# Local attention: the minimum of negated scaled scores as the exponentials' bias, a wait for each exponential, and another place for the split of the output weights

### What does this kernel compute?

```python
def _L0_attn_b_ref(x, wq, wk, wv, wo):          # 32 query heads, 8 key/value heads, HEAD_DIM 128
    q = _rope((x @ wq).reshape(B, S, 32, 128), pos)
    k = _rope((x @ wk).reshape(B, S, 8, 128), pos)
    v = (x @ wv).reshape(B, S, 8, 128)
    scores = jnp.einsum('bqhgd,bshd->bhgqs', qg, k) * 128 ** -0.5
    allowed = (j <= i) & (j > i - 128)
    attn = jax.nn.softmax(jnp.where(allowed, scores, neg), axis=-1)
    out = jnp.einsum('bhgqs,bshd->bqhgd', attn, v).reshape(B, S, 4096)
    return out @ wo

x = hidden_states                                # 4 x 512 x 512, float32
x = x + _L0_attn_a_ref(_layernorm(x), ...)       # causal attention, 32 heads of 16, ALiBi
x = x + _L0_ffn_ref(_layernorm(x), ...)
x = x + _L0_attn_b_ref(_layernorm(x), ...)       # local attention: where the change acts
x = x + _L0_ffn_ref(_layernorm(x), ...)
```

### What was edited?

The tables of cosine and sine carry the factor 128 ** -0.25, so that the scores come out scaled, and the rotation of keys takes the factor -1, so that they come out negated. The masking adds +1e30 outside the window and keeps a minimum, which is written to the bias tile; the separate operation that made the bias is gone, and each exponential (now with scale -1) waits for its own minimum. The rotation's three products use `scalar_tensor_tensor` in place of `tensor_tensor`. The split of a quarter of the output weights into high and low moves from units 0 to 3 to units 1 to 4, on ScalarE to a place right behind the copy of the turned probabilities.

```diff
 QH, KVH, HD = 32, 8, 128
 GRP = QH // KVH
 WINDOW = 128
-SM_SCALE = HD ** -0.5
+ROPE_SCALE = HD ** -0.25
 HALF = HD // 2
 UNITS = 2 * GRP
-BELOW_ALL = -3.0e38
+ABOVE_ALL = 3.0e38
 
 
 def window_attention(nc, drams, xt, consts, tables):
...
         vt = sb("v_by_dim", [P, S])
         ra, rb = sb("rope_straight", [P, 2, S]), sb("rope_crossed", [P, 2, S])
         probs = sb("probs", [P, 2, ST, 2 * P])
-        top, bias = sb("score_max", [P, 2, ST]), sb("exp_bias", [P, 2, ST])
+        bias = sb("exp_bias", [P, 2, ST])
         cos, sin, mask = sb("cos_table", [P, S]), sb("sin_table", [P, S]), sb("window_mask", [P, 2 * P])
         nothing = sb("nothing", [1, 1])
         total, share = sb("exp_sum", [P, 2, ST]), sb("exp_sum_inverse", [P, 2, ST])
...
         w_high, w_low = ({n: sem(f"b_{n}_{x}_ready") for n in ("wo", "wkv", "wq")} for x in ("high", "low"))
         crossed, roped, rope_high, rope_low = (sem(f"b_{n}") for n in ("rope_products", "roped", "rope_high", "rope_low"))
         vt_ready, v_high, v_low = sem("b_v_by_dim"), sem("b_v_high"), sem("b_v_low")
-        s_full, s_max, bias_ready, exp_done, p_ready = (
-            sem(f"b_{n}") for n in ("scores_full", "scores_max", "bias_ready", "exp_done", "probs_ready"))
+        s_full, s_max, exp_done, p_ready = (sem(f"b_{n}") for n in ("scores_full", "scores_max", "exp_done", "probs_ready"))
         pt_full, pt_high, pt_low, pv_done = (sem(f"b_{n}") for n in ("turned_full", "turned_high", "turned_low", "pv_done"))
         o_high, o_low = sem("b_o_high"), sem("b_o_low")
 
...
                     e.tensor_tensor(yl[:, d, half * S:(half + 1) * S], zf[:, half, d],
                                     f32(yh[:, d, half * S:(half + 1) * S]), ALU.subtract).then_inc(ln_yl, 1)
 
-            def find_max(it, n):
+            def find_min(it, n):
 
                 e.wait_ge(s_full, it * UNITS + n + 1)
                 e.memset(nothing[:, :], 0.0)
                 for t in range(ST):
                     k = slice(P if t == 0 else 0, 2 * P)
-                    e.tensor_tensor_reduce(probs[:, n % 2, t, k], scores[:, t, k], mask[:, k], 1.0, BELOW_ALL,
-                                           ALU.add, ALU.max, top[:, n % 2, t:t + 1]).then_inc(s_max, 1)
-                e.wait_ge(s_max, (it * UNITS + n + 1) * ST)
-                e.tensor_scalar(bias[:, n % 2], top[:, n % 2], -SM_SCALE, None, ALU.mult).then_inc(bias_ready, 1)
+                    e.tensor_tensor_reduce(probs[:, n % 2, t, k], scores[:, t, k], mask[:, k], 1.0, ABOVE_ALL,
+                                           ALU.add, ALU.min, bias[:, n % 2, t:t + 1]).then_inc(s_max, 1)
 
             def normalise(it, n, chain):
                 e.wait_ge(exp_done, (it * UNITS + n + 1) * ST)
...
                 slot, r = rope_of(it, kind, n)
                 e.wait_ge(ring_full[k], count)
                 e.wait_ge(rope_low, r)
-                e.tensor_tensor(ra[:, slot], ring[k][:, :], cos[:, :], ALU.mult)
-                e.tensor_tensor(rb[0:HALF, slot], ring[k][HALF:, :], sin[HALF:, :], ALU.mult)
-                e.tensor_tensor(rb[HALF:, slot], ring[k][0:HALF, :], sin[0:HALF, :], ALU.mult).then_inc(ring_free[k], 1)
+                sign = 1.0 if kind == "Q" else -1.0
+                upper, lower = slice(0, HALF), slice(HALF, P)
+                e.scalar_tensor_tensor(ra[:, slot], ring[k][:, :], sign, cos[:, :], ALU.mult, ALU.mult)
+                e.scalar_tensor_tensor(rb[upper, slot], ring[k][lower, :], sign, sin[lower, :], ALU.mult, ALU.mult)
+                e.scalar_tensor_tensor(rb[lower, slot], ring[k][upper, :], sign, sin[upper, :], ALU.mult, ALU.mult)\
+                    .then_inc(ring_free[k], 1)
 
             def low_values(it, n):
                 k, count = bank_of(it, "N", n)
...
                         rope(it, kind, n)
                     if kind == "N":
                         low_values(it, n)
-                find_max(it, UNITS)
+                find_min(it, UNITS)
                 normalise(it, UNITS, Chain(e, dve_step, pair * (6 + KVH * UNITS) + 6))
 
             def body(pair, g, it, first, last):
...
                         rope(it, kind, n)
                     low_probs(it, u)
                     if more:
-                        find_max(it, u + 1)
+                        find_min(it, u + 1)
                     if not (first and u < GRP):
                         add_out(pair, it, u)
                     for kind, n in steps[1:]:
...
                     e.copy(yh[:, d, half * S:(half + 1) * S], zf[:, half, d]).then_inc(ln_yh, 1)
 
             def exps(it, n):
-                e.wait_ge(bias_ready, it * UNITS + n + 1)
                 for t in range(ST):
+                    e.wait_ge(s_max, (it * UNITS + n) * ST + t + 1)
                     part = probs[:, n % 2, t, (P if t == 0 else 0):]
-                    e.activation(part, part, ACT.Exp, bias=bias[:, n % 2, t:t + 1], scale=SM_SCALE,
+                    e.activation(part, part, ACT.Exp, bias=bias[:, n % 2, t:t + 1], scale=-1.0,
                                  accum_out=total[:, n % 2, t:t + 1]).then_inc(exp_done, 1)
 
             def high_rope(it, kind, n):
...
                 for u in range(UNITS):
                     e.wait_ge(pt_full, it * UNITS + u + 1)
                     e.copy(pth[:, :], pt[:, 0:(2 * ST - 1) * P]).then_inc(pt_high, 1)
+                    if 0 < u <= DT:
+                        split_wo(it, u - 1, first)
                     steps = prepare(u, last)
                     for kind, n in steps[:1]:
                         high_rope(it, kind, n)
...
                             high_rope(it, kind, n)
                         elif kind == "V":
                             keep_values(it, n)
-                    if u < DT:
-                        split_wo(it, u, first)
                     if u == 4 and not last:
                         split_wkv(it + 1)
                     e.wait_ge(o_full, it * UNITS + u + 1)
...
                     for kind, n in prepare(u, last):
                         if kind in "QK":
                             rope(it, kind, n)
-                    if u < DT:
-                        cols = slice(u * P, (u + 1) * P)
-                        split("wo", it * DT + u, wol[:, :, cols], wo_raw[:, :, cols], woh[:, :, cols])
+                    if 0 < u <= DT:
+                        cols = slice((u - 1) * P, u * P)
+                        split("wo", it * DT + u - 1, wol[:, :, cols], wo_raw[:, :, cols], woh[:, :, cols])
                     if u == 4 and not last:
                         split("wkv", it + 1, wkvl[:, :], wkv_raw[:, :], wkvh[:, :])
                     if 3 <= u <= 6 and not last:
...
 
     inv_freq = np.float32(10000.0) ** (-np.arange(HALF, dtype=np.float32) / np.float32(HALF))
     angle = inv_freq[:, None] * np.arange(S, dtype=np.float32)[None, :]
-    cos, sin = np.cos(angle), np.sin(angle)
+    cos, sin = (np.float32(ROPE_SCALE) * f(angle) for f in (np.cos, np.sin))
 
     q, k = np.arange(P)[:, None], np.arange(P)[None, :]
-    window = np.where(np.concatenate([k > q, k <= q], axis=1), 0.0, -1.0e30).astype(np.float32)
+    window = np.where(np.concatenate([k > q, k <= q], axis=1), 0.0, 1.0e30).astype(np.float32)
     after = np.where(k > q, -1.0e30, 0.0).astype(np.float32)
     masks = np.stack([np.tile(m[r], (2, 1)) for m in (eye, after, after.T) for r in HALVES], axis=1)
     q_rows, k_rows = alibi_rows()
```

### What did one profiled run look like?

The page is one execution under the profiler, slowest core; times in us unless marked ns, Lnnn a source line. Parts: engine busy times, 40 slices in busy tenths (PEclk is TensorE's granted clock), DMA queues, the critical chain, the costliest instruction groups (busy, mean ns, idle before and its releaser), DMA issues. The chain is left out here.

```text
span 2987.2 us, 41870 instructions
## 1 busy us (share of the span) xinstructions
PE 2660.2 (89%) x14500; PEld 2053.5 (69%) x14500; DVE 2077.3 (70%) x4138; ACT 1125.2 (38%) x2440; POOL 990.1 (33%) x726
## 2 busy tenths in 40 slices
PE   5788888588899789999999987999999999699899
PEld 3444443376677578888888856888888887477677
DVE  4665553287777577877877847778778876677775
ACT  2354545232221344444444433444444443232221
POOL 2112101262221243444443413444444442352222
PEclk7888999799999999999999998999999999799999
DMA  5334332300000100111100100111001100200000
GB/s 170 86 88 124 87 80 63 123 1 1 1 0 1 58 29 8 35 35 35 35 28 7 36 30 8 36 36 35 28 7 35 35 21 1 111 1 15 14 14 14
DMA packets 114431, 117.52 MB, mean 39 GB/s; under 512 B 7204, under 2 KB 86948, under 8 KB 114276
## 3 DMA queue, kind: packets, MB, share of 16 engines
q1 hardware_dynamic: 113968, 115.77, 12.9%
q10 hardware_dynamic: 340, 0.14, 0.0%
HBM read 92.09 MB, written 22.68 MB: 38 GB/s over the span
## 5 line engine op out<-in xcount | busy, mean ns | idle before, releaser
L1857 POOL TENSOR_TENSOR rope_straight<-rope_straight,rope_crossed 128x512 f32<-128x512 f32 x160 | 206.7, 1292 | 477.3 <-DVE rope_crossed L1666 477.3
L539 POOL TENSOR_TENSOR f_hidden_low<-f_hidden,f_hidden_high 128x512 fp32r<-128x512 f32 x112 | 145.1, 1295 | 531.5 <-ACT f_hidden_high L485 531.5
L1762 ACT ACTIVATE probs<-probs,exp_bias 128x256 f32<-128x256 f32 (+1 forms) x512 | 240.7, 471 | 169.4 <-DVE exp_bias L1648 169.0
L954 DVE TENSOR_REDUCE a_max<-a_work 128x1 f32<-128x384 f32 (+3 forms) x352 | 205.1, 635 | 109.2 <-PE a_work L845 106.4
L1069 ACT ACTIVATE a_probs<-a_scores 128x512 f32<-128x512 f32 x320 | 173.9, 597 | 159.6 <-PE a_scores L867 81.6
L1507 PE MATMUL proj<-y_high,wq_high 128*128 128x512 f32 x512 | 213.1, 416 | 17.0 <-DVE y_low L1636 12.0
L1507 PE MATMUL w_sum<-o_high,wo_high 128*128 128x512 f32 x512 | 204.2, 399 | 7.6 <-DVE xt L1690 4.7
L1507 PE MATMUL proj<-y_low,wq_high 128*128 128x512 f32 x512 | 203.9, 398 | 0.0
L1507 PE MATMUL proj<-y_high,wq_low 128*128 128x512 f32 x512 | 203.6, 398 | 0.0
L1507 PE MATMUL w_sum<-o_high,wo_low 128*128 128x512 f32 x512 | 202.9, 396 | 0.0
L271 PE MATMUL f_hidden_sum<-f_z_high,f_w_high 128*128 128x512 f32 x448 | 189.7, 423 | 14.5 <-DVE f_hidden L392 14.5
(11 more groups left out here) (245 smaller groups left out, 7404.0 us busy)
## 6 DMA issues: line engine op xcount, KB each, us to landing
a_queries<-a_q_stacked SPq DMA_DIRECT2D x16, 1024.0 KB, 6.3
wq_raw<-in_L_attn_b_wq SPq DMA_DIRECT2D x32, 512.0 KB, 3.8
wo_raw<-in_L_attn_b_wo SPq DMA_DIRECT2D x16, 1024.0 KB, 7.0
a_q_stacked<-a_q_part_high SPq DMA_DIRECT2D x32, 256.0 KB
f_w_raw<-in_L_ffn_w SPq DMA_DIRECT2D x14, 512.0 KB, 10.4
f_w_raw<-in_L_ffn_w2t SPq DMA_DIRECT2D x14, 512.0 KB, 11.2
a_q_stacked<-a_q_part_low SPq DMA_DIRECT2D x16, 256.0 KB
wkv_raw<-in_L_attn_b_wk SPq DMA_DIRECT2D x16, 256.0 KB, 6.7
```

The costliest lines, as they stand in the source:

```text
L539: e.tensor_tensor(hl[:, j % 2], hm[:, :], f32(hh[:, j % 2]), ALU.subtract).then_inc(hl_ready, 1)
L954: e.tensor_reduce(mx[:, t % 2, to:to + nh], bank, AX.X, ALU.max).then_inc(work_free[k], 1)
L1762: e.activation(part, part, ACT.Exp, bias=bias[:, n % 2, t:t + 1], scale=SM_SCALE, accum_out=total[:, n % 2, t:t + 1]).then_inc(exp_done, 1)
L1857: e.tensor_tensor(ra[:, slot], ra[:, slot], rb[:, slot], ALU.add).then_inc(roped, 1)
```

### What were the times without the change?

| | us |
|---|---|
| time, median of 3 runs | 2987.91 |
| lowest and highest | 2985.77 to 2988.59 |
| the profiled execution's own time | 2989.21 |
| its span in the profile | 2987.2 |
| PE busy in the span | 2660.2 (89%) |
| VectorE (DVE) busy | 2077.3 (70%) |
| ScalarE (ACT) busy | 1125.2 (38%) |
| GpSimd (POOL) busy | 990.1 (33%) |
| window 1100 to 1200 us, local attention: PE busy | 96.87 of 100 |
| the same window: VectorE busy | 80.10 of 100 |

### What was predicted before the run?

PE's own work was taken as the floor; removing its 56.8 us of idle time before the turns, plus some 5 to 10 us hidden in listings, taken as 62 us, gave 2926 us, between 2912 and 2948.

### What happened to the run time?

Run time went down by 0.89%.

| | before | after |
|---|---|---|
| time, median of 4 runs, us | 2988.25 | 2960.86 |
| lowest and highest | 2985.77 to 2990.54 | 2958.39 to 2965.01 |
| ratio, 95% interval | | 0.9911, [0.9895, 0.9926] |
| span of the profiled execution | 2987.2 | 2957.1 |
| local attention, from its first to its last matmul | 1545.2 | 1521.0 |

The kernel is faster by 27.4 us, less than half of the 62 us that were forecast. The stage that was changed gave 24.2 us of the 30.1 us between the two spans. The other 5.9 us lie in layers that are the same in both kernels, ahead of this stage, and say nothing about the change.

What follows compares the result with a forecast made beforehand.

Steps and rivals of the forecast that it cites:

- What bounds the stage: Local attention: PE's own work is the floor; its wait for VectorE's normalising before each turn, 56.8 us, can be won.
- The sum of 62 us: Whole gain in local attention: PE's 56.8 us idle before the turns plus an estimated 5 to 10 us hidden in listings.
- The moved split takes GpSimd's subtraction off the scaling: VectorE's normalising: issuing the output weights' split elsewhere frees four scalings of GpSimd's subtraction, 2.10 us beside it, 1.08 alone.
- Both lie on the same chain and can be won only once: Earlier exponentials and the moved split both shorten the chain before PE's turn; its 56.8 us stall is won only once.
- The single waits cost nothing: ScalarE's exponentials: three more waits per unit cost nothing on the chain, as ScalarE is idle two thirds of the time.
- the three-operand form: VectorE's rotations with a factor: 686 ns on 128x512 from PSUM against 684 ns for a plain product, so nothing added.
- the half-rate outcome: Rival: VectorE's 160 rotations at half rate, each about 1.4 us longer, time near 3120 us; chance of slower 0.04.

### Why was the prediction wrong?

**The main cause.** In a group of eight units in mid stage the change took away 2.3 us of PE's idle time and brought 2.0 us back in another unit, so that little more than what it won at the two ends of each pass was left. In that unit, after the change, GpSimd's subtractions for the output weights, the key and value weights and a query's weights run from 1535.5 to 1540.7 us with one gap of 0.28 us, and VectorE's four scalings of the probabilities, which are held up while GpSimd works, take 4.58 us instead of 1.08; PE waits 2.02 us, in 14 of 16 groups. With ScalarE's copy of the key and value weights moved by one line, so that GpSimd's subtraction of them began some 0.8 us later, the same kernel took 2926.2 us, and in unit 5 in place of unit 4 it took 2932.7; as it is, it took 2960.9. These were measured on different chips; each against the kernel before on its own chip, they gave 58.3, 55.3 and 27.4 us. So the collision cost 28 to 31 us of the 62 that were forecast.

**What bounds the stage: right.** The forecast said that PE's own work is the floor and that the turn's wait for the scaling is what can be won. The scaling's chain was shortened, ScalarE's wait for the bias went from 169.0 to 6.4 us, and in mid stage the waits in the first two units of each group went to nothing.

**The sum of 62 us: near the size for a change that does not collide, in part by luck.** It was PE's idle 56.8 us before the turns plus 5 to 10 us hidden by how matmuls are listed. The minima and single waits alone, with the split of the output weights where it had been, gave 55 us (2933.0 against 2988.0). But part of the 56.8 us was not to be had by this chain: the 0.49 us before the turn after a key projection, twice in a group. There the rotated key comes late: with the scaling in a form that writes a row sum and takes 1.55 us there in place of 2.0, the wait only moved behind the turn, to the scores, and a group took 86.9 us in place of 87.0. It went when the key was projected earlier (84.9 us). Of PE's idle time before the turns, as listed, only 39.2 us went in the kernel that gave 55 us. The rest was the hidden part of each gap and things that the forecast did not have: so in the last group of the kernel before PE's granted clock averaged 0.52 for 7 us behind a wait of 2.80 us, and was 1.00 behind the shorter wait of 1.18 us. Had the sum been taken unit by unit, it would have shown the part at the key.

**"The moved split takes GpSimd's subtraction off the scaling": the step that failed.** It was read from units 0 and 1, where it is true: 2.1 us became 1.1 and 1.4. The forecast did not follow the split into the unit where it arrives. In unit 4 GpSimd already had the key and value weights (2.4 to 2.6 us) and a query's weights (1.3 us) to do, right behind the exponentials; the output weights' 1.3 us ahead of them filled the time in which the scaling would have run. The trace of before showed how little room there was: in unit 4 the key and value subtraction starts 0.78 us behind the scaling, which takes 1.08 us.

```profile
1552.85 1.08 DVE L1655 TENSOR_SCALAR probs<-probs,exp_sum_inverse 128x128 f32<-128x128 f32 x4
1553.63 2.56 POOL L1864 TENSOR_TENSOR wkv_low<-wkv_raw,wkv_high 128x1024 fp32r<-128x1024 f32 x1 [3.05 <-ACT wkv_high L1785]
```

**"Both lie on the same chain and can be won only once": right, and too mild.** The moved split alone gave 30 us (2957.6), the minima and waits alone 55 us, and both together 27 us. In mid stage either part alone brings a group from 89.5 us to 87.0 or 87.5, so there they do overlap. But the parts did not merely overlap, they spoiled one another: the collision needs the early subtraction and the early exponentials. With the split moved and the bias operation kept, unit 4's scaling took 1.08 us.

**"The single waits cost nothing": right for the instruction, wrong for the time.** With one wait for all four minima and everything else as changed the kernel took 2934.5 us, which is 51 us less than the kernel before on its chip and not 27. The exponentials then end about 0.5 us later, and the scaling starts just as the output weights' subtraction ends. None of its four parts is held up, and it is nearly done when the key and value subtraction starts. As for the rotation, 688 ns for the three-operand form against 684 ns was forecast as nothing and was nothing; the half-rate outcome did not occur; its price was added up wrongly, for 160 times 1.4 us less 62 us lead to some 3150 us and not to 3120.

**What kind of wait it is.** With the scaling in the form that also writes a row sum, and no other change, four scalings took 1.55 us in every unit of mid stage and the kernel 2930.4 us. With a form that reads a second tensor from on-chip memory they took up to 4.98 us and the kernel 3008.5 us, in one run. Neither touches a semaphore. The Trainium skill, page "SBUF — State Buffer", section "Who interferes with whom", says that a plain `tensor_scalar` in its two-port mode and an instruction with two SBUF inputs contend with GpSimd (the latter where GpSimd reads SBUF) for a shared pair of ports, that the one that comes second blocks for the whole instruction, and that the form writing its accumulator does not take that mode. By these numbers, and by the ends of the scalings, 0.09 to 0.15 us behind those of GpSimd's subtractions, the trace agrees in all three; that the plain form runs in the two-port mode no row shows by itself.

**A smaller share.** In 2 of the 14 places PE's granted clock fell behind the idle 2 us, to 0.76 on average over 7 us, and the group took 1.5 us more. In the kernels without the collision no mid-stage group took over 0.1 us longer than its neighbours. Why it fell in two places and not in twelve is open.

### What carries over to other kernels?

When work of one engine is moved, follow it to where it lands and write down what that engine and its neighbours do there: VectorE's scaling waited for GpSimd without a semaphore, and such a wait shows only as an instruction that takes longer (here 4.58 us for 1.08). A busy row whose mean rises though nobody changed it (449 to 500 ns) is the mark to look for. Run the parts of a change apart: two gains of 55 and 30 us gave 27 together, and moving one line, so that its work came some 0.8 us later, brought the gain to 58.

### What did the runs show of the hardware?

- The bias operation, on four columns, took 1.00 us in most units and ended with GpSimd's subtraction of the query beside it; in the kernel before, in the one unit of a group in which GpSimd was idle at that moment, it took 0.17 us. So most of the removed operation's own time was a wait of this same kind.
- In unit 4 the two engines took turns: of four scalings issued one behind another, the first waited for a subtraction's end, the second ran free in a gap of 0.28 us, the third (2.55 us) waited for the next subtraction and the fourth (1.35 us) for the one after, though that one followed its forerunner without a gap. By this one place a row of short scalings pays for each of GpSimd's instructions beside it and not only for the first.
- In the key units the first of the four scalings took 1.21 us and ended 0.08 us behind GpSimd's sum of the key's rotation: so most of the 2.0 us there is the same wait.
- The row-sum form of the scaling cost 1.55 us for four and did not wait in mid stage; the plain form cost 1.08 us alone and 1.4 to 4.6 us beside GpSimd. Where the collision was away, the kernel's time was about the same with either form (2930.4 us and 2926.2 to 2934.5 us).
